# Splitting the hand-over of the last token tile between ScalarE and VectorE, in a fused sparse-attention and gated local-transformer kernel

### What is the reference?

```python
x, xn = L0_attn_x, _layernorm(L0_attn_x)          # (4, 512, 128)
# _L0_attn_ref: N_HEAD = 8, D_HEAD = 64, K_TS = 96 keys, LW = 64 local ones
c_kv = x @ W_dkv                                   # 32 latent features
I = where(causal, -inf, where(local, inf, sum_h relu(q_i @ k_i) * idx_w))
_, idx = top_k(I, 96)                              # the 64 local keys and 32 "far" ones
key_c, value = (c_kv @ W_uk)[idx], (c_kv @ W_uv)[idx]
query_c = (x @ W_dq) @ W_uq
query_r, key_r = rotated softplus of (c_q @ W_qr), (x @ W_kr)[idx]
scores = (query_c . key_c + query_r . key_r) * scale
attn = softmax(scores, axis=-1)
s = (attn @ value) @ W_out
# _L0_ffn_ref: two layers of windowed attention, layer norm and gelu-gated feed-forward
g = silu(_L0_ffn_ref(xn, ...))
return x + s * g
```

### What was edited?

`copy_OT` of the last tile is split: ScalarE copies octets 0 and 1 (eight copies), VectorE octets 2 and 3 (eight copies, `copy_OT_half`, between `add_residual(2)` and `gate_out(3)`), and `project_out(3)` waits for both. For the last tile too, the sums are inverted and the probabilities normed on VectorE in two halves of four heads each (`norm_last`): the first half behind a new signal of the fourth exponential, and the transposes of heads 0 to 3 wait for the first half alone. Three semaphores are added, which are among those cleared in each pass. All other tiles are as before.

```diff
@@ Signals
+        self.jprob_half = sem("jprob_half")
+        self.jnormed_half = sem("jnormed_half")
+        self.oT_half = sem("oT_half")
@@ attend, TensorE, probs_T(i)
                 if i == TILES - 1:
                     spin(nc, k, k.X[:, 0, :], 8)
-                pe.wait_ge(a.jnormed, i + 1)
+                if i < TILES - 1:
+                    pe.wait_ge(a.jnormed, i + 1)
                 for h in range(HEADS):
+                    if i == TILES - 1 and h == 0:
+                        pe.wait_ge(a.jnormed_half, 1)
+                    if i == TILES - 1 and h == HEADS // 2:
+                        pe.wait_ge(a.jnormed, TILES)
                     last = nc.tensor.transpose(...)
@@ project_out(i)
                 pe.wait_ge(a.oT_ready, i + 1)
+                if i == TILES - 1:
+                    pe.wait_ge(a.oT_half, 1)
@@ ScalarE, exps(i)
+                    if i == TILES - 1 and h == HEADS // 2 - 1:
+                        last.then_inc(a.jprob_half, 1)
@@ copy_OT(i)
-                for qd in range(4):
+                for qd in range(4 if i < TILES - 1 else 2):
@@ VectorE
+            def copy_OT_half():
+                dve.wait_ge(rW.full, rW.nth(f"pv{TILES - 1}"))
+                for qd in range(2, 4):
+                    heads = octet_out(qd).rearrange("p (t g h) -> p h g t", g=GR, h=HEADS)
+                    for j in range(4):
+                        last = ve.tensor_copy(OT[32 * j:32 * j + 32, :, :].rearrange("p u (g t) -> p u g t", g=GR)[:, :, :, 8 * qd:8 * qd + 8],
+                                              heads[:, j::4, :, :])
+                last.then_inc(a.oT_half, 1)
+
+            def norm_last():
+                i, m = TILES - 1, HEADS // 2
+                for part, done, signal in ((slice(0, m), (a.jprob_half, 1), a.jnormed_half),
+                                           (slice(m, HEADS), (a.jprob_ready, TILES), a.jnormed)):
+                    dve.wait_ge(*done)
+                    link(ve.reciprocal(rrec[:, i % 2, part], rsum[:, i % 2, part]))
+                    ve.tensor_tensor(SC[:, i % 2, part, :], SC[:, i % 2, part, :],
+                                     rrec[:, i % 2, part].unsqueeze(2).broadcast_to([P, m, J]), ALU.mult).then_inc(signal, 1)
@@ VectorE, order
             next_moments()
-            recips(3)
-            norm_probs(3)
+            norm_last()
             spread_blocks(3)
             norm_next()
             gate_out(2)
             add_residual(2)
+            copy_OT_half()
             gate_out(3)
             add_residual(3)
```

### What does the profiler show before the change?

How to read it: one execution, slowest core, us unless ns; L and a number is a source line. 1 busy time by engine, 2 the same in 40 slices (tenths; PEclk the granted TensorE clock), 3 DMA queues, 4 the chain that set the end, 5 groups by cost and what they waited for, 6 DMA issues and landing times. The chain is left out here.

```text
span 1209.1 us, 22874 instructions
## 1 busy us (share of the span) xinstructions
PE 962.8 (80%) x8528; PEld 564.5 (47%) x8528; DVE 802.7 (66%) x1627; ACT 656.6 (54%) x1676; POOL 269.4 (22%) x198
## 2 busy tenths in 40 slices
PE   3788979688488987878759898877966889796894
PEld 2253353467235344256633535345742443534673
DVE  2645878598453686859726289677963449775885
ACT  1265557466436554747544656655563655564674
POOL 0322640000042362000103247000003307400000
PEclk9999888899689987889859999888987999877996
DMA  8010010775001010178301001066620100007750
GB/s 289 1 32 9 19 22 15 140 122 71 9 11 24 9 23 20 52 123 124 49 7 27 6 9 24 19 115 112 95 28 5 32 9 19 18 20 134 118 80 8
DMA packets 236477, 61.91 MB, mean 51 GB/s; under 512 B 221152, under 2 KB 231904, under 8 KB 236000
## 3 DMA queue, kind: packets, MB, share of 16 engines
q1 hardware_dynamic: 236352, 60.28, 26.6%
HBM read 45.45 MB, written 7.47 MB: 44 GB/s over the span
## 5 line engine op out<-in xcount | busy, mean ns | idle before, releaser
L2030 DVE TENSOR_REDUCE xnT<-PS 32x64 f32<-32x192 f32 x256 | 90.8, 355 | 38.3 <-ACT V L1907 35.3
L1659 PE MATMUL PS<-onehot,CX 128*96 128x512 bf16 x320 | 86.7, 404 | 34.4 <-DVE onehot L2005 31.3
L1891 ACT ACTIVATE KC<-PS 96x1024 bf16<-96x1024 f32 x64 | 65.0, 1016 | 61.7 <-PE PS L1659 61.6
L797 ACT ACTIVATE S<-PS,nmax 128x128 f32<-128x128 f32 x256 | 89.9, 396 | 13.1 <-DVE nmax L1033 13.1
L1876 POOL TENSOR_TENSOR SC<-SC,jrec 128x1280 f32<-128x1280 f32 x12 | 28.9, 2409 | 293.2 <-DVE jrec L2062 293.2
L1669 PE MATMUL PS<-onehot,XR 128*96 128x128 bf16 x1280 | 85.5, 223 | 2.0 <-DVE KR L2013 1.8
L1669 PEld LDWEIGHTS PS<-onehot,XR 128*96 128x96 bf16 x1280 | 79.4, 127 | 11.1 <-DVE KR L2013 7.8
L785 ACT ACTIVATE sq<-PS 128x512 f32<-128x512 f32 x64 | 38.1, 595 | 85.4 <-PE PS L447 65.3
L446 PE MATMUL PS<-hT,wts 128*128 128x512 f32 x128 | 73.1, 654 | 10.9 <-DVE hT L989 5.9
L712 POOL TENSOR_TENSOR S<-S,rrec 128x1024 f32<-128x1024 f32 x32 | 60.7, 1896 | 82.8 <-DVE rrec L1038 82.7
L1697 PE MATMUL PS<-q3c,KC 96*128 96x128 bf16 x512 | 62.4, 226 | 16.1 <-DVE xnT L2030 12.2
(11 more groups left out here) (246 smaller groups left out, 2272.1 us busy)
## 6 DMA issues: line engine op xcount, KB each, us to landing
q3c<-q_scratch SPq DMA_DIRECT2D x96, 96.0 KB, 3.4
q3r<-q_scratch SPq DMA_DIRECT2D x96, 96.0 KB, 3.7
idxb<-idx_scratch SPq DMA_DIRECT2D x32, 256.0 KB, 3.5
xn<-idx_scratch SPq DMA_DIRECT2D x32, 256.0 KB, 4.7
v<-v SPq DMA_DIRECT2D x56, 128.0 KB, 2.3
q_scratch<-q3s SPq DMA_DIRECT2D x16, 384.0 KB, 2.8
consts<-consts_dram SPq DMA_DIRECT2D x1, 2691.5 KB, 9.1
wts<-weights_dram SPq DMA_DIRECT2D x1, 2560.0 KB, 20.3
```

The source lines that it names most:

```text
L797: last = op(S[:, i, h, :], reg[:, h // 4, (h % 4) * P:(h % 4 + 1) * P], ACT.Exp, bias=nmax[:, i, h:h + 1], accum_out=rsum[:, i, h:h + 1])
L1659: last = mm(k.Z[0:96, e, :], k.CX[:, j, :], onehot[:, n % 2, j, e * 512:(e + 1) * 512], start=(j == 0), stop=(j == i))
L1891: op(KC[:, i % 2, :, :].rearrange("p t (g r) -> p t g r", g=GR)[:, :, :, q * RB:(q + 1) * RB], k.Z[0:96, :, :].rearrange("p a (r g t) -> p ...
L2030: last = ve.tensor_reduce(SN[32 * g:32 * g + 32, :, 8 * o:8 * o + 8].rearrange("p h t -> p t h"), part, AX.X, ALU.add)
```

### How fast was the old version?

| what | value |
|---|---|
| median of 3 runs | 1207.23 us (1204.27, 1207.23, 1211.63) |
| profiled execution, time | 1210.87 us |
| its span | 1209.1 us |
| mean granted TensorE clock | 0.895 of full speed |
| busy: PE / DVE / ACT / POOL | 962.8 / 802.7 / 656.6 / 269.4 us |
| 22874 instructions | |

### What happened to the run time?

New time over old: 0.9935, so faster.

| | before | after |
|---|---|---|
| median, 20 runs each | 1210.17 us (1202.02 to 1216.57) | 1202.29 us (1191.61 to 1212.5) |
| ratio, 95% interval | | 0.9935 (0.991 to 0.996) |
| span of the profiled execution | 1209.1 us | 1198.2 us |
| instructions | 22874 | 22894 |

The change makes the kernel 0.65% faster, 7.9 us by the medians; the forecast was 7.3 us less than before, and 1199.9 us. In time, the interval of the ratio runs from 4.8 to 10.9 us less.

What follows compares the result with a forecast made beforehand. Bound at each sequence's end by one strand passing between engines, not TensorE work: 1.79 - 0.05 = 1.74 us, four times 7.0, plus half-likely clock 0.6, gives 7.3 off the 1207.23 median: 1199.9 us, range 1195.5 to 1208.

Steps and rivals of the forecast that it cites:

- The strand: End of each sequence's attend: engines wait on one another from tile 2's copies to the last residual; weigh(3) should not move.
- Half of the copies: Last tile's OT copies: ScalarE's eight take 1.80 us, VectorE's eight 1.81 beside them, instead of 3.60; saves 1.79 us per sequence.
- One more wait: TensorE before project_out(3): a second, already met wait costs between nothing and 0.15 us; taken as 0.05 per sequence.
- Norming in halves: Last tile's probabilities on VectorE: second product ends 0.1 us earlier, transposes start as before; worth nothing.
- Semaphores: GpSimd at the head of the next sequence: three more clears cost at most 0.4 us, hidden.
- Clock: Fourth sequence's tail: last three matmul groups can fall in the high clock, perhaps 0.6 us less, once; half likely.
- B: Rival: TensorE's clock rises at once in the next sequence, up to 3.0 us in each of three; 1190.9 us; chance 0.06.
- C's first form: Rival, no gain: both engines take turns on one PSUM bank, 3.61 us; 1207.2 us; chance 0.17 for both forms.
- C's second form: Rival, no gain: next sequence's start hangs on something other than the last residual; 1207.2 us; chance 0.17 for both forms.
- D: Rival, slower: VectorE's last-tile copies take up to 1.04 us each, 18.9 us more in all; 1226.1 us; chance 0.05.

Runs made afterwards that it cites:

- the repetition: The unaltered changed kernel timed again against the kernel before, beside the split copies alone: ratio 0.9912 (0.9875 to 0.9948).

### Why was the prediction right?

- *The size.* The measured median, 1202.3 us, is 2.4 us above the forecast, since the kernel before measured 1210.2 over 20 executions and not the 1207.2 of three. The difference, 7.9 us, is 0.6 from the forecast 7.3, closer than the timing can tell: its interval is 4.8 to 10.9 us, and the repetition gave 0.9912, 10.6 us. So that the two agree to 0.6 us is in part luck. The firmer test is the tails at an equal clock: four times 1.71 us, 6.8, where the sum had 7.0. The prediction's words that a measurement can tell about 1% were too cautious: with 20 executions of each kernel, the interval for 0.65% excludes no change.
- *The strand.* Right. The last residual of each sequence hangs on copies of tile 2, `PB`, layer norm, gate, residual, `weigh(3)`, copies, projection; taking the layer norm (1.11 us) out of it moved A by 1.0 us. Taking out the copies to `PB` as well (1.53) moved it by 0.8 more and not by 1.5, because `project_out(2)` (0.68), which had run beside them, is then what the gate waits for.
- *Half of the copies.* Right in kind and size: 1.81 us was forecast for VectorE, 1.89 came; 226 ns a copy was forecast from the two PSUM rows, 224 is the median, and 0.236 the distance between two. 1.80 for ScalarE came as 1.78. The saving at an equal clock is 1.71 us per sequence, 1.74 was forecast. The estimate of 192 ns from the page "VectorE: DVE Perf Modes" of the Trainium skill, section "The TRN2 errata", was too low by 32; it did not reach the sum.
- *One more wait.* 0.14 us between VectorE's last copy and the projection (1194.12 to 1194.26), as the 0.15 of before: the second wait costs nothing that can be seen.
- *Norming in halves.* Right that it is worth nothing, and why. Its own times were off: the second product ends 0.46 us earlier against the last sum, not 0.1. VectorE began 0.66 us ahead of the last sum (0.55 in the forecast), and from the first reciprocal to the second product it took 1.13 us (1.37), the reciprocals of four being 0.15 to 0.17 long. It changed nothing, as the slack only grew.
- *Semaphores.* Hidden, as forecast: GpSimd's first memset comes 4.59 to 4.60 us behind the last residual, and came 4.60 to 4.63 behind it before.
- *Clock.* The half likely 0.6 us in the fourth tail came: 7.81 to 5.49 is 2.3 us, 1.7 by the copies and 0.6 by the projection (1.15 to 0.68) and the transpose (0.44 to 0.30). The forecast counted the last tail alone, though any tail can come high: before, one of four had the high clock throughout `weigh(3)`, after, two. The number can't be put down to the change: the level at `weigh(3)` is settled before the split copies of that tail run, and which tails come high changes from execution to execution of the same kernel (first and fourth tail, then third and fourth of the changed kernel). What the change itself adds is 0.6 us in each tail that comes high; the other 0.4 (8.19 to 7.81) is in such a tail before the change too.
- *Why the clock reached further.* The rows speak against the reading that less idle time kept it up. The windows of three tails, the fourth before, the fourth after and the fourth with all copies on VectorE, have a stretch of the high clock of the same length, about 10.2 us, over 3.79, 2.07 and 3.91 us of idle time (columns as in the windows above; the clock is the third number from the end):

```profile
1190.80:1194.20 3.40, 3.40 (x58) 1.58 (x50) 2.14 (x3) 3.24 (x17) 0.00 (x0) 0.50 0.00 0
1194.30:1204.40 10.10, 3.63 (x95) 2.82 (x94) 3.11 (x10) 5.30 (x21) 0.00 (x0) 1.00 0.03 8
1204.50:1206.80 2.30, 1.51 (x5) 0.95 (x5) 0.57 (x2) 0.00 (x0) 0.00 (x0) 0.50 0.00 0
```

```profile
1182.00:1185.35 3.35, 3.35 (x74) 1.76 (x67) 2.50 (x9) 3.21 (x17) 0.00 (x0) 0.50 0.00 0
1185.45:1195.60 10.15, 4.91 (x101) 3.60 (x99) 5.18 (x19) 3.97 (x15) 0.00 (x0) 1.00 0.03 9
1195.70:1196.00 0.30, 0.02 (x1) 0.00 (x0) 0.24 (x1) 0.00 (x0) 0.00 (x0) 0.50 0.00 0
```

```profile
1188.75:1198.90 10.15, 4.13 (x96) 2.94 (x94) 6.11 (x24) 2.44 (x8) 0.00 (x0) 1.00 0.03 9
1199.00:1202.00 3.00, 1.64 (x5) 1.11 (x5) 0.98 (x4) 0.00 (x0) 0.00 (x0) 0.50 0.00 0
```

The projection starts 10.2 us behind the rise before, 8.9 after and 10.9 in the third kernel: the shorter copies brought it inside a stretch that ended when it did anyway. So the prediction's words, that the last matmuls can fall in the stretch with the high clock, had it right. All 18 tails that come high, in the ten profiles with useless matmuls, have a stretch of this length; in the other 22 it is 6.8 us or less and ends ahead of `weigh(3)` or in about its first microsecond. No run isolates what decides between the two.
- *The rivals.* B (clock in the next sequence) did not come: the first 10 us of TensorE there ran on 0.65, 0.70 and 0.68 before and on 0.57, 0.69 and 0.57 after (the first in the window below, which answers to the last of the earlier trace rows). C's first form is excluded: both engines keep their pace on one bank, in different partitions. This is what the Trainium skill says in "PSUM — Partial Sum Buffer", section "PSUM bank collisions raise a hardware error", for different 32-partition quadrants, and the trace agrees: eight copies of each take 1.78 and 1.89 us side by side, 16 take 3.60 and 3.73 alone. C's second form is excluded as well: the next sequence's first matmul stays 5.1 to 5.2 us behind the last residual. D needed more than 0.45 us for a copy, and one took 0.236.

```profile
330.24:340.24 10.00, 8.56 (x15) 3.87 (x16) 2.62 (x4) 3.08 (x5) 3.17 (x5) 0.57 0.01 2
```

What stays open: the first timing of the copies alone (0.9986) against its repetition (0.9929), with tails that agree to 0.9 us. Both intervals hold 0.9954 to 0.9965, so the spread of executions elsewhere in the 1200 us can explain it; no run isolates where that spread arises.

### What carries over to other kernels?

In a stretch where engines hand one strand to each other, the price of an operation is its whole duration, and splitting it between two idle engines gives back what the longer half leaves, whatever the busy shares of the page are. Before splitting, look along the same strand for work that merely stands in its order: moving a layer norm by two calls gave 1.0 us per sequence and narrowing one wait 0.8, as much together as the split. Where a gain is half a percent, judge it by the distance between two events in each repetition of the pattern, which agreed to 0.03 us here wherever the clock was alike, where timed ratios had intervals of 0.3% to either side, about 4 us.

### What did the runs show of the hardware?

- ScalarE and VectorE reading one PSUM bank in different partitions at once: 213 and 224 ns for 32x64, alone 214 and 220.
- TensorE's clock in the tails: it rose 0.6 to 4.0 us behind the start of the eight useless matmuls in all 40 tails that have them, and was high at `weigh(3)` in none of the four without them. In the 18 tails that kept it through `weigh(3)` the high stretch was about 10.2 us long, over 2.07 us of idle time ahead of the projection as over 2.84, 3.79 and 3.91. A projection that began up to 9.4 us behind the rise was high to its end (0.68), one at 9.9 in part (0.88), those at 10.2 and 10.9 low (1.15 and 1.19). The level that a tail arrives with is worth 1.0 us from `weigh(3)` on with the split copies, and 0.4 without.
